# A recurrence's product with 64 instead of 65 output columns, on eight cores

## What was changed

`AC`, the number of columns of the step's weights, becomes 64. With it the zero column of `L0aa` is gone, and the product writes 64 instead of 65 partitions of its bank. Silu read only the first 64 before too.

```diff
 S = 64
-AC = S + 1
+AC = S
```

## The program it belongs to

```python
x = x + attention(x, ctx)                      # 8 heads of 16
U = (layernorm(x) @ W_in.T + b_in) @ Bmat      # (4, 512, 64)
def step(s, u):                                # 512 steps, one after the other
    s = silu(s @ A.T) + u                      # s: 64 values a batch
    return s, s
x = x + states @ Cmat + ...                    # then three more attention blocks and an MLP
```

## The kernel as it stood

| what | us or ns |
|---|---|
| TensorE, matmuls: busy | 456.9 us, 88% of the span |
| TensorE, weight loads: busy | 256.3 us |
| ScalarE, Silu of a step | 511 of 164 ns |
| stretch of the recurrence | 44.8 to 369.9 us |
| granted clock, 124 to 370 us | 1.00 |
| warm products 128 x 256 bf16 (steps with other work) | 180 of 270 ns mean |
| weight load of a step, 128 x 65 f32 | 1022 of 137 ns mean |
| weight load 128 x 64 f32 (keys left over, last block) | 32 of 134 ns median |

### Its profile

The page is one execution under the profiler, slowest core; times in us unless marked ns, Lnnn a source line. Parts: engine busy times, 40 slices in busy tenths (PEclk is TensorE's granted clock), DMA queues, the critical chain, the costliest instruction groups (busy, mean ns, idle before and its releaser), DMA issues.

```text
span 519.7 us, 9547 instructions; the slowest of 8 cores (511.1 to 519.7 us)
## 1 busy us (share of the span) xinstructions
PE 456.9 (88%) x3765; PEld 256.3 (49%) x3765; DVE 196.3 (38%) x575; ACT 158.9 (31%) x631; POOL 28.2 (5%) x60
## 2 busy tenths in 40 slices
PE   1386799999999999999999999999878878689987
PEld 0143455554545544445545454465445534348776
DVE  2546544022441521241523054403454772532522
ACT  1012123622235322335223623462250024026020
POOL 2108100000000000000000000000000000000000
PEclk9998799999999999999999999999996998989999
DMA  4393410000100020100010020000100100000000
GB/s 111 94 258 120 120 22 0 1 3 1 32 1 1 16 61 1 33 1 1 21 41 1 2 47 16 1 2 1 32 0 2 30 1 1 1 2 1 0 7 6
DMA packets 24388, 14.23 MB, mean 27 GB/s; under 512 B 20786, under 2 KB 23346, under 8 KB 24082
## 3 DMA queue, kind: packets, MB, share of 16 engines
q1 hardware_dynamic: 24056, 12.89, 9.5%
q10 hardware_dynamic: 288, 0.73, 0.5%
HBM read 10.19 MB, written 3.42 MB: 26 GB/s over the span
## 4 chain that ended last, share of the span: by engine, by line
PE 75%; DVE 12%; ACT 5%; issue 4%; DMA 3%; POOL 1%; SPq 0%; DVEq 0%; ACTq 0%; POOLq 0%
PE bank L863 73%; DVE negmax L1457 2%; DMA residual<-in_x 2%; ACT probs L1227 1%; ACT L1248 1%; DVE parts L1276 1%; ACT L1227 1%; PE bank L1098 1%; POOL rstd L847 1%; DMA parts_dram<-parts 1%; PE bank L895 1%; DMA L_queries<-parts_dram 1%; DVE parts L1278 1%; ACT probs_left L1227 1%; DVE projected L1279 1%
## 5 line engine op out<-in xcount | busy, mean ns | idle before, releaser
L863 PE MATMUL bank<-warm_columns,warm_weights 128*128 128x512 bf16 (+2 forms) x997 | 246.5, 313 | 5.4 <-ACT probs L1227 3.2
L863 PEld LDWEIGHTS bank<-states_and_inputs,params 128*65 128x65 f32 x1022 | 101.7, 137 | 125.4 <-ACT states_and_inputs L1248 115.4
L1248 ACT ACTIVATE states_and_inputs<-bank 64x1 f32<-64x1 f32 x511 | 83.9, 164 | 207.6 <-PE bank L863 207.5
L863 PE MATMUL bank<-states_and_inputs,params 128*65 128x1 f32 x1022 | 140.4, 206 | 1.1 <-ACT states_and_inputs L1248 0.9
L863 PEld LDWEIGHTS bank<-warm_columns,warm_weights 128*128 128x128 bf16 x997 | 90.2, 114 | 16.4 <-issue 7.9
L1457 DVE TENSOR_REDUCE negmax<-bank 128x2 f32<-128x320 f32 (+4 forms) x100 | 53.5, 548 | 58.5 <-PE bank L863 58.3
L1227 ACT ACTIVATE probs<-bank 128x512 f32<-128x512 f32 x64 | 37.1, 596 | 27.8 <-PE bank L863 27.3
L847 POOL TENSOR_TENSOR rstd<-rstd 128x1 f32<-128x1 f32 (+2 forms) x19 | 11.3, 592 | 439.3 <-DVE rstd L1321 439.3
L1473 DVE COPY attended<-bank 128x512 f32<-128x512 f32 (+1 forms) x10 | 5.8, 585 | 61.9 <-PE bank L863 61.9
L863 PE MATMUL bank<-L_queries,L_keys 102*128 102x128 bf16 (+4 forms) x224 | 24.2, 253 | 2.9 <-DVE L_queries L1412 1.9
L863 PE MATMUL bank<-L_keys,L_queries 96*128 96x160 bf16 (+2 forms) x96 | 24.9, 333 | 2.1 <-DVE negmax L1457 1.0
(11 more groups left out here) (170 smaller groups left out, 421.1 us busy)
## 6 DMA issues: line engine op xcount, KB each, us to landing
params<-in_params SPq DMA_DIRECT2D x1, 2125.0 KB, 16.7
parts_dram<-parts SPq DMA_DIRECT2D x10, 192.0 KB, 2.2
params<-in_params SPq DMA_DIRECT2D x1, 1670.0 KB, 11.1
L2S_keys<-parts_dram SPq DMA_DIRECT2D x8, 96.0 KB
parts_dram<-parts SPq DMA_DIRECT2D x3, 240.0 KB, 3.9
consts<-in_consts SPq DMA_DIRECT2D x1, 672.0 KB, 17.6
parts_dram<-parts SPq DMA_DIRECT2D x1, 576.0 KB, 3.1
L_queries<-parts_dram SPq DMA_DIRECT2D x1, 576.0 KB
```

The source lines that it names most:

```text
L863: return nc.tensor.matmul(out, lhsT, rhs, start=start, stop=stop, skip_group_check=True)
L1248: nc.scalar.activation(ZU[0:S, t:t + 1], SCAN[0:S, t:t + 1], ACT.Silu).then_inc(silu_ready, 1)
```

## A guess before measuring

It took the recurrence as bound by a chain of weight load and product, Silu, next step; 29 to 61 us on plain steps and 5 to 25 on others, less 3 saved, were summed to about 50: 571 us, range 538 to 612.

## Timing with the edit

Run time went up by 14.1%.

The changed kernel takes 597.14 us (median of 4, 594.59 to 599.09) against 521.69 us, a ratio of 1.1408 with an interval of 1.1358 to 1.1459: 75 us slower. The spans of its cores fall into two groups, 568.1 to 573.6 us (cores 0, 2, 4, 7) and 590.8 to 594.8 us (cores 1, 3, 5, 6); the slowest, core 1, is the page's.

The account below looks back on a forecast made before the run.

Parts of the forecast that it names:

- a wait twice a step: In each step, switching between weights of 64 and 128 columns was said to stop loads overlapping, adding 0.09 to 0.19 us.
- The saving of 3 ns a load: In the step's weight loads, one column less was to save at most 3 ns for each of 1022, 3 us in all.
- steps of 0.62 to 0.72 us: Plain steps of the recurrence, 0.53 us before, were to grow by 0.09 to 0.19 us, 29 to 61 us over some 321.
- 5 to 25 for the others: The 180 or so steps with other work, the wait partly hidden, were to add 0.03 to 0.14 us each.
- The wait of up to 0.12 us behind the narrow loads: In a step, between the two narrow loads (0.19 us) and the warm load: 0.17 less 0.05 us, estimated from the last block.
- The last term: In a plain step, the next narrow load was to come 0.15 us after the second warm product's start, itself 0.21 after the first.
- a possible extra: Over the kernel, less TensorE work per microsecond might also cost the granted clock, called dearer still; no size given.

## Review

### Why the kernel became slower, and where the prediction was right and wrong

**The cause.** Leaving out the 65th column puts the step's weights at 64 columns between products with weights of 128, and TensorE does not overlap the two widths: the load of the other width comes only when the products ahead are nearly through (the warm load 0.20 us behind the step's, not 0.09). The next step's load then comes 0.11 instead of 0.05 us after Silu, and a plain step lasts 0.58 instead of 0.53 us; over all steps it is 0.060 us each, 31 us in 511. With the warm products narrowed to 64 columns as well, a plain step was back at 0.53 us with its 64-column product kept; with the step at 65 columns and the second warm product at 64 instead, it lasted 0.62 us and the kernel took 569.0 us. So it is the change of width, not the narrow product. The rest is the granted clock, on the core that ended last, whose span grew by 79 us: 0.50 (1.2 GHz) for the first 73 us of the recurrence, about 26 us lost, and for 57 us more near 350 us, about 22 us lost, on that core and three others. With 65 columns up to token 128 the first stretch was gone (0.98 in the mean to 125 us); with twelve warm products in a row at tokens 16 and 408 the changed kernel fell from 597.1 to 561.1 us.

**Right: the direction and the mechanism.** The prediction read from a few steps of the last block, where 64-column loads stand between 128-column ones, that loads of different width wait for each other, and said that this would add a wait twice a step. The Trainium skill, in "TensorEngine Tiling (Array Packing)", section Key Properties, states that changing the tiling mode drains TensorE. The trace agrees: the warm load moved from 0.09 to 0.20 us behind the step's load. The saving of 3 ns a load did not show: the step's loads have a median of 136 instead of 137 ns.

**Wrong in size: the wait.** Forecast were steps of 0.62 to 0.72 us and a sum of about 50 us, which lies below the middle of its own terms (29 to 61 for plain steps and 5 to 25 for the others, less 3: 31 to 83); measured were 0.58 us and 31 us. Two terms were too large. The warm load was put at 0.21 to 0.31 us in and came at 0.20. The wait of up to 0.12 us behind the narrow loads, carried over from the last block with the time of 127 columns already taken off, was 0.01 us here. Why so little of it is left was not tried, but the rows say where to look: in the last block too the wide load, at 468.59 us, comes 0.07 us before the modelled end of the narrow products,

```profile
468.22 0.44 PE L863 MATMUL bank<-L_queries,L_keys_left 128*64 128x128 f32 x4
```

and in the step it comes 0.08 us before it (220.29 against 220.37). By these rows it is the products that the wide load waits for, and those of the last block trail further behind their loads. And the warm products were put 0.05 us behind their load, as in an overlapped step; here they started 0.01 us behind it. The last term, the next narrow load 0.36 us after the first warm product, measured 0.37. Plain steps pay 0.052 us, 17 us in 321; the other 190 steps share the 14 us left, within the 5 to 25 us allowed for them.

**Wrong as put: the clock.** The clock stood in the prediction only as a possible extra without a price and without a place. It cost more than the waits on the four slower cores (26 + 22 us against 31) and nearly as much on the others (26). Its place could have been read: the kernel before loses the clock at the start too (0.80 in the mean from 44 to 57 us on core 1) and has it back after some 4 us of steps at half clock. With the change of width a step at half clock lasts 0.95 instead of 0.67 us, and the low stretch went on into the first burst (attention products led by four warm products of 512 columns), at 113 to 117 us. The reason offered, less TensorE work per microsecond, was not borne out as far as it means warm columns: 128 more of them in each plain step left the clock at 0.50 over the same stretches and made the kernel slower, 620.8 us. What came before it rose was work with few changes of width or none: a burst (its narrow products come eight in a row), twelve products in a row, or, in the kernel before, steps of 65 columns. The Trainium skill has in "TensorE: Matmul & The Clock Gate", Part 1: "the default state is throttled, and activity releases the throttle". The return within 4.57 us of products in a row agrees. The low stretch does not: by the records TensorE was busy 73.0 of 73.0 us there while the clock stayed at half, and the measurement decides.

That the measured 597 us lay inside the range of 538 to 612 is luck in part, because two errors went opposite ways: the waits were 19 us less than forecast, the clock up to 48 us more.

**Open.** Why the clock falls near 350 us on some cores only was not tried. It falls behind steps with small gaps in TensorE's work (busy 1.67 of 2.00 us from 346 to 348 us on core 1), but core 0 had gaps of the same size and did not fall. Which cores fell went with the time at which they came there, not with the gaps alone: with 65 columns up to token 128 they were the three that reached token 128 first (123.9 to 124.9 us, the others from 128.1), with more warm columns the two that reached it last (165.6 and 167.3 us, the others up to 164.7). Whether the twelve products at token 408 kept the clock up is not shown, as they met it full. Nor was it separated which part of a step with a change of width keeps the clock down: with the warm products at 64 columns too, five plain steps in a row, without a change, left the clock at half in two places on one core, and in a third the full clock came right behind them.

### What to carry to other kernels

Weights of 64 columns between weights of 128 are not a smaller form of the same work: look in the trace for a load that no longer lies beneath the product ahead, and count the changes of width on the chain before counting columns. A padded column that keeps neighbouring products at one width can be worth its load many times over; where narrow products are wanted, make their neighbours as narrow, which here gave back 42 of the 75 us. Where a kernel's clock already dips, price a longer step at half clock, and ask what ends the dip.

### What was not expected of the hardware

The change of width costs a plain step five times as much at half clock, 0.27 us against 0.05, not twice. The low clock behaved as a state: the same 64-column steps ran for 73 us at 0.50 in the changed kernel and for 346 us at 1.00 after twelve products in a row had raised it (core 5, 62 to 408 us). And 128 more warm columns in each plain step did not raise it.
